# Loading the second text group in two halves around the fifth embedding chunk

### What is the reference?

```python
h = patches(x) @ tok_W                                  # 8 x 64 x 256
h = concatenate([h, txt], axis=1)                       # 8 x 192 x 256
n = layernorm(h)
q, k, v = [sigmoid(4 * (batchnorm(n @ W.T) - 1)) for W in (Wq, Wk, Wv)]
vv = einsum('bhnd,bhne->bhde', v_heads, v_heads)
h = h + einsum('bhnd,bhde->bhne', (q * k)_heads * scale, vv) @ Wp.T + bp
f = layernorm(gelu(layernorm(h) @ absmean(W_fc).T))     # 1024 hidden features
h = h + f @ absmean(W_proj).T
```

### What does the change do?

The load of the second text group (4 tiles, 512 KB) becomes two loads of two tiles each (256 KB each), with a semaphore each. The first half stays where the whole load was, in front of chunk 4; the second half is issued behind chunk 4. VectorE waits for the first half ahead of the statistics of the second group, and for the second half ahead of the third of its four tiles. SyncE issues one DMA more.

```diff
-        text_loaded = [sem("text_loaded_g1"), sem("text_loaded_g2")]
+        text_loaded = [sem("text_loaded_g1"), sem("text_loaded_g2_a"), sem("text_loaded_g2_b")]
...
-            def load_text(n):
-                sp.dma_start(h[:, GROUP_TILES * (n + 1):GROUP_TILES * (n + 2), :], text_in[n])\
-                    .then_inc(text_loaded[n], 16)
+            def load_first_text():
+                sp.dma_start(h[:, GROUP_TILES:2 * GROUP_TILES, :], text_in[0]).then_inc(text_loaded[0], 16)
+
+            def load_second_text(half):
+                t0 = 2 * GROUP_TILES + 2 * half
+                sp.dma_start(h[:, t0:t0 + 2, :], text_in[1][:, 2 * half:2 * half + 2, :]).then_inc(text_loaded[1 + half], 16)
...
-            load_text(0)
+            load_first_text()
             load_embed(3)
-            load_text(1)
+            load_second_text(0)
             load_embed(4)
+            load_second_text(1)
...
-            def norm_statistics(layer, done, tiles, embedded=False, between=None):
+            def norm_statistics(layer, done, tiles, embedded=False, between=None, second_half=None):
 
                 for t in tiles:
+                    if second_half is not None and t == tiles[2]:
+                        second_half()
...
-            norm_statistics(0, GROUP_TILES, tiles_of(second))
+
+            def second_text_complete():
+                dve.wait_ge(text_loaded[2], 16)
+
+            norm_statistics(0, GROUP_TILES, tiles_of(second), second_half=second_text_complete)
```

### What did one profiled run look like?

The page is one execution under the profiler, slowest core; times in us unless marked ns, Lnnn a source line. Parts: engine busy times, 40 slices in busy tenths (PEclk is TensorE's granted clock), DMA queues, the critical chain, the costliest instruction groups (busy, mean ns, idle before and its releaser), DMA issues.

```text
span 125.3 us, 2541 instructions
## 1 busy us (share of the span) xinstructions
PE 121.2 (97%) x966; PEld 106.0 (85%) x966; DVE 97.2 (78%) x237; ACT 73.2 (58%) x115; POOL 57.7 (46%) x81
## 2 busy tenths in 40 slices
PE   7998999999999999999999999999999999999991
PEld 7976887888888797889987778888899899999990
DVE  0028698998969985769899999998899959995621
ACT  4001949999999367798247568886944647440000
POOL 1004303012110537179859999598939896300000
PEclk9999999999999999999999999999999999999999
DMA  4999993012000030000000000000001111012212
GB/s 124 297 391 399 409 415 137 5 40 46 0 0 3 5 83 6 0 0 5 0 0 0 0 0 8 0 3 0 5 0 42 42 42 31 16 55 71 84 50 81
DMA packets 4620, 9.06 MB, mean 72 GB/s; under 512 B 640, under 2 KB 2688, under 8 KB 4352
## 3 DMA queue, kind: packets, MB, share of 16 engines
q1 hardware_dynamic: 4608, 8.90, 20.3%
HBM read 6.80 MB, written 1.57 MB: 67 GB/s over the span
## 4 chain that ended last, share of the span: by engine, by line
PE 88%; DMA 7%; SPq 2%; DVE 0%; issue 0%; DVEq 0%
PE psum L436 20%; PE psum L496 18%; PE psum L442 11%; PE psum L585 9%; PE psum L594 9%; DMA embed<-embed_in 7%; PE psum L624 3%; PE psum L564 3%; PE psum L538 3%; PE psum L569 3%; PE psum L451 2%; PE psum L565 2%; PE psum L463 2%; PE psum L514 2%; SPq L388 1%; PE psum L523 1%
## 5 line engine op out<-in xcount | busy, mean ns | idle before, releaser
L436 PE MATMUL psum<-down_sign,gT_hi 128*128 128x256 f32 x96 | 23.6, 286 | 0.0
L436 PE MATMUL psum<-down_sign,gT_lo 128*128 128x256 f32 x96 | 23.3, 283 | 0.0
L814 ACT ACTIVATE gT_hi<-psum,columns 128x512 fp32r<-128x512 f32 x24 | 15.1, 688 | 7.8 <-PE psum L442 7.8
L436 PEld LDWEIGHTS psum<-down_sign,gT_lo 128*128 128x128 f32 x96 | 18.4, 191 | 0.1
L436 PEld LDWEIGHTS psum<-down_sign,gT_hi 128*128 128x128 f32 x96 | 18.3, 191 | 0.1
L1142 DVE SCALAR_TENSOR_TENSOR gT_lo<-psum,columns,gT_hi 128x512 fp32r<-128x512 f32 x24 | 16.9, 744 | 1.6 <-ACT gT_hi L814 1.5
L808 ACT ACTIVATE g<-psum,norm_rstd 128x1024 f32<-128x1024 f32 x12 | 13.4, 1115 | 6.1 <-PE psum L594 5.7
L1127 DVE BATCH_NORM_STATS2 g_stats<-g 128x6 f32<-128x512 f32 x24 | 15.2, 674 | 0.0
L772 ACT ACTIVATE act_qkv<-psum,bn_shift,bn_slope 128x512 f32<-128x512 f32 x18 | 12.7, 777 | 3.1 <-DVE bn_shift L1102 3.1
L1028 DVE BATCH_NORM_STATS2 norm_stats<-h 128x6 f32<-128x256 f32 x20 | 7.3, 413 | 9.0 <-DMA h<-text_in 8.9
L585 PE MATMUL psum<-up_sign,x2T_hi 128*128 128x512 f32 x48 | 13.9, 411 | 0.0
(11 more groups left out here) (110 smaller groups left out, 246.3 us busy)
## 6 DMA issues: line engine op xcount, KB each, us to landing
embed<-embed_in SPq DMA_DIRECT2D x6, 384.0 KB, 6.3
out<-h SPq DMA_DIRECT2D x12, 128.0 KB, 1.7
h<-text_in SPq DMA_DIRECT2D x2, 512.0 KB, 7.1
w_up<-w_up_in SPq DMA_DIRECT2D x1, 1024.0 KB, 9.6
w_down<-w_down_in SPq DMA_DIRECT2D x1, 1024.0 KB, 11.6
w_qkv<-w_qkv_in SPq DMA_DIRECT2D x1, 512.0 KB, 8.4
w_qkv<-w_qkv_in SPq DMA_DIRECT2D x1, 256.0 KB, 7.7
w_proj<-w_proj_in SPq DMA_DIRECT2D x1, 256.0 KB, 11.7
```

The source lines that it names most:

```text
L436: last = pe.matmul(dst, stationary, moving, start=(i == 0), stop=(i == len(pairs) - 1))
L814: act.activation(gT_hi[s % 2][:, c, :], full(("gT", c, order[s])), ACT.Copy, scale=ln_w[:, c:c + 1])\
```

### How fast was the old version?

| what | value |
|---|---|
| median of 3 runs | 126.76 us (126.55 to 127.03) |
| time of the profiled execution | 127.07 us |
| its span in the trace | 125.3 us |
| TensorE busy | 121.2 us (97% of the span) |
| VectorE busy | 97.2 us (78%) |
| ScalarE busy | 73.2 us (58%) |
| GpSimd busy | 57.7 us (46%) |
| DMA | 9.06 MB, on average 72 GB/s |
| TensorE share of the chain that ended last | 88% |
| DMA share of that chain | 7%, all of it embedding chunks |

### Faster or slower?

The edit hardly moved the run time (+0.45%).

| | before | changed |
|---|---|---|
| median | 126.77 us (126.0 to 127.24, 22 runs) | 127.28 us (126.68 to 128.1, 22 runs) |
| ratio to before | | 1.0045, 95% interval 1.0027 to 1.0063 |
| time of the profiled execution | 127.07 us | 126.77 us |
| its span | 125.3 us | 125.0 us |
| TensorE busy | 121.2 us | 120.9 us |

By the ratio the changed kernel is slower by 0.45%, which is 0.57 us of 126.77 us (0.34 to 0.80 us): within the half per cent, though the interval reaches over it. The two profiled executions point the other way, 125.0 against 125.3 us, because they are no typical pair: the one of before took 127.07 us, above the median of its 22 runs, and the one of the changed kernel 126.77 us, close to the fastest of its 22 (126.68 us). So the spans can't be subtracted. The rows can still be read, against a common mark.

A forecast was written before the change was run, and what follows sets the result against it. From about 12 us TensorE was taken as nearly always busy, so the end moves by what it loses or gains before 22 us: gain 0, stall 0.35, so 126.76 + 0.35 = 127.1 us, range 126.6 to 127.6.

The forecast's parts named there:

- That chunk 4 comes earlier gives nothing: TensorE's early embedding products: chunk 4 about 0.6 us earlier, TensorE waits only 0.28 us for it, chunk 5 no earlier; gain 0.
- Where the second half lands: Loads of the second text group: the second half lands where chunk 4 landed, near 11.8 us; statistics end some 0.36 us later.
- The size of the stall: TensorE ahead of the first V product, near 16.5 us: a stall of about 0.35 us from the later VectorE chain.
- The extra issue, named as a way to slower: Loads: extra issue and smaller pieces make the second half land 0.4 us later still, for 127.6 us; slower 0.21 overall.
- The other way to slower: Image group's transposes: the shifted VectorE chain delays them once more, for 127.6 us; slower 0.21 overall.
- No later idle time in which to give it back: TensorE after the stall near 16.5 us: no later idle time, so the loss of about 0.35 us stays.

### Why was the prediction right in its sum, and where a step missed?

The prediction said 127.1 us (126.6 to 127.6), a loss of about 0.35 us. Measured were 127.28 us, and 0.57 us of loss by the ratio (0.34 to 0.80 us).

**Main cause.** The second half of the second text group lands about 1.1 us later than the whole group did (3.31 instead of 2.23 us after the first text group), so VectorE ends the group's statistics 0.43 us later. Behind them, without slack, come the power that GpSimd computes for the normalisation, the normalisation, the low part of V's weights and the low part of the first group's transposes, which frees the PSUM bank that TensorE claims for its first V product. That product starts 0.42 us later against the first text group's landing. With the same loads, but with the statistics of the second half's two tiles taken from the tiles of the first half, so that they don't wait for it, the kernel was 0.29 us faster than before instead of 0.57 us slower. When VectorE waited longer, with the whole group behind chunk 4 or the second half behind chunk 5, the V product started 1.07 and 1.70 us later and the kernel took 0.85 and 1.38 us more.

**That chunk 4 comes earlier gives nothing: right.** TensorE's wait of 0.28 us ahead of chunk 4 went away, but it now waits 0.16 and 0.16 us for ScalarE's tiles of the first text group, and chunk 5 starts 6.20 us after that group's landing, before 6.19 us. The work behind chunk 4 needs ScalarE's tiles, which don't depend on the change.

**Where the second half lands: right.** The prediction put it where chunk 4 landed in the kernel before, some 3.25 us after the first text group; it was 3.31 us. The Trainium skill says in "DMA: Bandwidth & Descriptors", section "Queues, rings and completion order", that a DMA engine consumes a ring's descriptors in order; the traces here agree, as the half came 3.31 us after the first text group behind chunk 4 and 4.58 us after it behind chunk 5.

**The size of the stall: a little small.** 0.35 us was forecast, and the trace has 0.42 us; 0.06 us of the difference is the half's later landing. The timed difference of 0.57 us is larger by another 0.15 us, but its interval (0.34 to 0.80 us) holds 0.35 and 0.42 us too.

**The extra issue, named as a way to slower: no cost seen.** With both halves in front of chunk 4, so with the same number of DMAs as in the change, the kernel was 0.23 us faster than before. The other way to slower, that the image group's transposes come later once more, isn't seen either: they start 5.14 us behind the first V product in the changed kernel (21.60 - 16.46) and 5.13 us in the kernel before (21.61 - 16.48).

**"No later idle time in which to give it back": missed as a statement on the waits, though nothing was given back.** The prediction said that behind the stall TensorE has no idle time. The trace of the kernel before has two weight loads in the feed-forward part that wait for VectorE and that the changed kernel's trace doesn't have:

```profile
77.61 0.86 PEld L442 LDWEIGHTS psum<-squares,g 128*128 128x128 f32 x8 [0.28 <-DVE x2T_low L1061]
...
81.88 0.42 PEld L442 LDWEIGHTS psum<-squares,g 128*128 128x128 f32 x4 [0.24 <-DVE gT_lo L1142]
```

The last block of 96 down products starts at 111.06 us in the kernel before and at 110.76 us in the changed one (chains that ended last):

```profile
111.06 11.52 PE psum L436 x96
```

```profile
110.76 11.52 PE psum L440 x96
```

So from the first V product to that block it takes 110.76 - 16.46 = 94.30 us without these waits and 111.06 - 16.48 = 94.58 us with them. With the landing this explains the spans: -0.44 us (first text group earlier), +0.42 us (the change), -0.28 us (no such waits) is -0.30 us, and the spans read 125.0 against 125.3 us. The step didn't spoil the sum, since these waits are not slack that takes up the early loss: with the whole group behind chunk 4 and with the second half behind chunk 5 (V product 1.07 and 1.70 us late) the waits were there, and the stretch took 94.65 and 94.62 us.

**What stays open.** The two waits in the feed-forward part are in four of the six traces, with the V product early (0.15 us) and late (1.70 us) alike. Whether they come as often in the changed kernel as before, and so have a share in the 0.57 us, isn't known: one execution of each kernel was profiled.

### What carries over to other kernels?

A load that is moved earlier is worth only what the wait behind it can give up: ask which other input the next work needs, and when that comes. A split load helps the consumer of its first part, but the part that is put back sets when the last consumer ends, so follow the consumer on the engine with the fixed order, through its waits, to the next buffer that the bottleneck claims. The Trainium skill says in "Perfetto Trace Analysis", section "DMA Optimizations", that a split may let some DMAs start sooner and may let the whole task end sooner if the DMA engines are generally idle. Here they were not: in the kernel before they moved 297 to 415 GB/s from about 3 to 19 us. Of the kernels that do all the work with a split load, the one that kept the bytes in their old order was faster, by 0.23 us, and the two that put a half further back were slower.

### What did the runs show of the hardware?

The loads don't land at the same time in each execution: the first text group landed between 8.03 and 8.85 us in six profiled executions whose loads up to there are the same. In the traces this goes into the span in full: the landing, the time from it to the first V product, the stretch to the last block of down products and the 14.24 us from its start to the end add up to the span in all six, to the 0.1 us that it is given in. The spread of 0.8 us is larger than the effect studied, so of two single traces only differences against a common landing are worth reading.

The two waits in the feed-forward part go back to one small VectorE instruction at 72.30 us, some 5 and 10 us ahead of them, the same instruction on the same data in both kernels. First the kernel before, then the changed kernel (timelines of VectorE and GpSimd):

```profile
72.30 0.47 DVE L1036 SCALAR_TENSOR_TENSOR norm_var<-norm_moments,norm_eps 128x2 f32<-128x2 f32 x1
71.39 1.83 POOL L928 TENSOR_SCALAR xn<-h,norm_moments 128x256 f32<-128x256 f32 x2
```

```profile
72.30 0.16 DVE L1042 SCALAR_TENSOR_TENSOR norm_var<-norm_moments,norm_eps 128x2 f32<-128x2 f32 x1
71.39 1.86 POOL L932 TENSOR_SCALAR xn<-h,norm_moments 128x256 f32<-128x256 f32 x2
```

It took 0.47 or 0.48 us in four of the six profiled kernels and 0.16 us in the other two, always while GpSimd passed from the first to the second of its two operations; where it was short, GpSimd's two operations took 1.86 or 1.87 us together, and where it was long, 1.83 us. In the kernel before VectorE is some 0.31 us late from there on (it starts the low part that the second weight load waits for at 80.43 instead of 80.11 us), and TensorE's weight loads wait for it twice, 0.28 and 0.24 us; in the two kernels with the short one these waits are absent. The Trainium skill says in "SBUF — State Buffer", section "SBUF: two separate sides", that a VectorE instruction with two SBUF inputs and a GpSimd instruction that reads SBUF share a pair of ports, and that the first to start holds the pair for its whole instruction while the other is blocked. The trace agrees in part: in each case one of the two engines is slower and the other is not. But the long VectorE instruction ended at 72.77 us, while GpSimd's second operation ran from 72.30 to 73.22 us, so VectorE was not held up for the whole of that operation. No run took GpSimd's operation away, so that the shared ports are the cause is argued and not shown.
